# The layer-norm apply after the output projection moved from VectorE to GpSimd

### What is the reference?

```python
x = layernorm(x + attention(x, Wq, Wk, Wv, Wo, bo))
# ffn:
shared = silu(x @ Sg) * (x @ Su) @ Sd
probs = softmax(x @ Wr)                      # 16 experts, top 2 kept in cw
for e in range(16):
    routed += silu(x @ Wg[e]) * (x @ Wu[e]) @ Wd[e] * cw[:, e]
x = layernorm(x + routed + shared)
# layernorm(x) = (x - mean) / sqrt(var + 1e-5)
```

### What was edited?

In `wo_ln1_half` the 16 operations that normalize a block are issued to GpSimd instead of VectorE. They count on the semaphore `pl`, the addition waits for its own multiplication, and the matmul that spreads the next block's scales waits for the last addition of the block before.

```diff
--- before.py
+++ after.py
@@ -703,6 +703,7 @@
 
         def wo_ln1_half(h, a_done):
             xn1_tok = [[None] * NCH for _ in range(NQ)]
+            last_n = [[]]
             last_xt_read = [None]
             wo_last = [None]
             ln_done = {-1: []}
@@ -781,23 +782,25 @@
 
             def rows_norm(q, wo_mm_last):
                 ab_, bb_, sx, sq_last = stats_tok.pop(q)
-                be2, ae = ln_rows_post(ab_, bb_)
+                be2, ae = ln_rows_post(ab_, bb_, extra=last_n[0])
                 n_last = None
                 for mc in range(NCH):
                     rsl = abuf[:, AHI + mc * QT:AHI + (mc + 1) * QT]
-                    P.emit("vector",
-                           lambda e, mc=mc, q=q, rsl=rsl:
-                               e.tensor_tensor(abuf[:, mc * TH + q * QT:mc * TH + (q + 1) * QT],
-                                               rsl, ab2[:, 0:QT], ALU.mult),
-                           deps=[ae, wo_mm_last])
+                    ml = P.emit(
+                        "gpsimd",
+                        lambda e, mc=mc, q=q, rsl=rsl:
+                            e.tensor_tensor(abuf[:, mc * TH + q * QT:mc * TH + (q + 1) * QT],
+                                            rsl, ab2[:, 0:QT], ALU.mult),
+                        deps=[ae, wo_mm_last], inc="pl")
                     xn1_tok[q][mc] = P.emit(
-                        "vector",
+                        "gpsimd",
                         lambda e, mc=mc, q=q:
                             e.tensor_tensor(abuf[:, mc * TH + q * QT:mc * TH + (q + 1) * QT],
                                             abuf[:, mc * TH + q * QT:mc * TH + (q + 1) * QT],
                                             ab2[:, QT:E2], ALU.add),
-                        deps=[be2], inc="dve")
+                        deps=[be2, ml], inc="pl")
                     n_last = xn1_tok[q][mc]
+                last_n[0] = [n_last]
                 ln_done[q] = [sx, sq_last, n_last]
 
             wo_mm_of = {}
```

### Where does the old version spend its time?

The page is one execution under the profiler, slowest core; times in us unless marked ns, Lnnn a source line. Parts: engine busy times, 40 slices in busy tenths (PEclk is TensorE's granted clock), DMA queues, the critical chain, the costliest instruction groups (busy, mean ns, idle before and its releaser), DMA issues.

```text
span 6789.7 us, 78819 instructions; the slowest of 8 cores (6761.4 to 6789.7 us)
## 1 busy us (share of the span) xinstructions
PE 6072.9 (89%) x27000; PEld 2217.2 (33%) x27000; DVE 2475.1 (36%) x3406; ACT 2609.8 (38%) x2903; POOL 735.3 (11%) x691
## 2 busy tenths in 40 slices
PE   6888888888878888888889999999989999999996
PEld 2332233322322222222234444444433444444442
DVE  2333333333532222222434344433432444344435
ACT  2566655576257777777421111111122111111112
POOL 0000000000000000000001222222232222222221
PEclk8998898998889889999899999999999999999997
DMA  4000000000000000000111222222212222221111
GB/s 77 18 7 12 18 18 18 24 7 18 1 30 18 18 18 18 18 13 13 19 48 34 38 38 38 38 38 38 38 44 62 38 38 38 38 38 37 33 25 50
DMA packets 53590, 198.43 MB, mean 29 GB/s; under 512 B 5072, under 2 KB 27728, under 8 KB 36960
## 3 DMA queue, kind: packets, MB, share of 16 engines
q0 software_dynamic: 27648, 140.55, 11.3%
q1 hardware_dynamic: 25280, 44.46, 1.9%
q10 hardware_dynamic: 288, 8.39, 0.3%
HBM read 291.85 MB, written 37.88 MB: 49 GB/s over the span
## 4 chain that ended last, share of the span: by engine, by line
PE 67%; ACT 17%; DVE 7%; issue 6%; DMA 3%; DVEq 0%; ACTq 0%; SPq 0%; POOLq 0%
ACT pt L551 16%; PE psA L1203 15%; PE psS L1150 15%; PE psS L1137 11%; PE psS L528 4%; PE psA L563 4%; PE psV L1137 4%; PE psA L571 3%; PE psS L720 2%; PE psV L310 2%; PE psM L246 1%; DVE recipb L669 1%; DMA wbB<-scr 1%; PE psM L658 1%; PE psM L648 1%
## 5 line engine op out<-in xcount | busy, mean ns | idle before, releaser
L551 ACT ACTIVATE pt<-psS,biasb 128x1024 bf16<-128x1024 f32 x2048 | 2105.1, 1159 | 664.4 <-PE psS L536 627.7
L1158 ACT ACTIVATE sq<-psS 128x512 bf16<-128x512 f32 x432 | 258.0, 597 | 2262.7 <-PE psS L1137 2251.6
L528 PE MATMUL psS<-qtb,wbB 64*128 64x512 bf16 x2048 | 813.9, 403 | 198.7 <-ACT pt L551 86.5
L1164 DVE TENSOR_TENSOR abuf<-psS,sq 128x512 bf16<-128x512 f32 x576 | 398.2, 691 | 1620.8 <-PE psS L1150 1611.6
L563 PE MATMUL psA<-pt,wbA 128*65 128x512 bf16 x2048 | 875.1, 427 | 30.1 <-ACT pt L551 25.1
L536 PE MATMUL psS<-qtb,wbB 64*128 64x512 bf16 x2048 | 833.6, 412 | 0.0
L571 PE MATMUL psA<-pt,wbA 128*65 128x512 bf16 x2048 | 828.9, 405 | 0.0
L1175 POOL TENSOR_TENSOR abuf<-abuf,qtb 128x512 bf16<-128x512 bf16 x512 | 585.5, 1151 | 1519.9 <-DVE abuf L1164 1519.4
L1203 PE MATMUL psA<-abuf,wbB 128*128 128x512 bf16 x2304 | 561.9, 384 | 62.1 <-DVE abuf L1231 25.7
L1203 PE MATMUL psA<-abuf,wbA 128*128 128x512 bf16 x2304 | 549.6, 381 | 20.9 <-ACT abuf L1223 4.7
L528 PEld LDWEIGHTS psS<-qtb,wbB 64*128 64x128 bf16 x2048 | 187.0, 94 | 1157.9 <-issue 1157.9
(11 more groups left out here) (169 smaller groups left out, 5417.0 us busy)
## 6 DMA issues: line engine op xcount, KB each, us to landing
wbA<-moew POOLq DMA_DIRECT2D x54, 1024.0 KB, 7.8
wbB<-moew POOLq DMA_DIRECT2D x54, 1024.0 KB, 8.4
wbA<-attnw POOLq DMA_DIRECT2D x16, 768.0 KB, 7.0
scr<-wbA SPq DMA_DIRECT2D x8, 1040.0 KB, 3.9
xt<-xti POOLq DMA_DIRECT2D x8, 1024.0 KB, 8.7
scr<-wbB SPq DMA_DIRECT2D x8, 1024.0 KB, 3.9
out<-astg SPq DMA_DIRECT2D x16, 512.0 KB, 2.8
wbA<-scr SPq DMA_DIRECT2D x56, 130.0 KB, 2.1
```

The source lines that it names most:

```text
L528: e.matmul(psS[sl][:, 0:QT], kt_v[0:64, j * 128:(j + 1) * 128], qtb[0:64, sl_q * QT:(sl_q + 1) * QT], start=True, stop=True),
L551: e.activation(pt[:, sl * E2:(sl + 1) * E2], psS[j % 2][:, 0:E2], AF.Exp, bias=biasb[:, sl_q:sl_q + 1]),
L1164: e.tensor_tensor(abuf[:, hb + fc * QT:hb + (fc + 1) * QT], up[:, uo:uo + QT], sq[:, :], ALU.mult),
```

### How fast was the old version?

| what | value |
|---|---|
| time, median of 2 runs | 7171.23 us (7085.27 to 7257.19) |
| time of the profiled execution | 6791.26 us |
| its span on the slowest core | 6789.7 us |
| TensorE matmul busy | 6072.9 us (89%) |
| VectorE busy | 2475.1 us (36%) |
| ScalarE busy | 2609.8 us (38%) |
| GpSimd busy | 735.3 us (11%) |
| stretch 1749 to 1915 us, first `wo_ln1_half` | TensorE 127.13 us, VectorE 96.85 us, GpSimd 0.53 us busy, granted clock 0.81 |
| stretch 3300 to 3470 us, second `wo_ln1_half` | TensorE 132.08 us, VectorE 98.16 us, GpSimd 2.64 us busy, granted clock 0.83 |

### What was predicted before the run?

The prediction took the serial normalization chain in the output projection, with GpSimd's in-order weight loads behind it, to set the loss: 74 - 4 + 34 = 104 us on 7171 us, giving 7275 us, range 7150 to 7385.

### Did it help?

Run time went up by 1.4%.

| what | before | after |
|---|---|---|
| time, median | 7156.78 us (10 runs) | 7173.69 us (13 runs) |
| ratio of after to before | 1 | 1.0143, 95% interval 1.0113 to 1.0172 |
| span of the profiled execution, core 6 | 6761.8 us | 6876.8 us |
| GpSimd busy, whole span, slowest core (5 before, 3 after) | 735.3 us | 881.9 us |

The kernel is 1.4% slower. On the span of about 6785 us that is 97 us, with the interval 77 to 117 us. Whatever the kernel, some executions are slower and show a lower granted clock on one die or on both, so the medians, which mix both kinds, do not tell the effect, the ratio is taken from the faster kind, and the stretches are read on cores of a die that was not slowed. Here that is core 6 in both kernels, with a granted clock of 0.94.

The account below looks back on a forecast made before the run.

Parts of the forecast that it names:

- The chain of a block: Output projection with layer norm: 16 serial operations, 8.5 us a block on VectorE, 20.8 us on GpSimd; VectorE has nothing to overlap.
- The waits of 16.3 us: TensorE's waits in the router's product for each normalized piece, 16.3 us read as lying over four blocks.
- 12.3 us per block: Output projection: extra time of a block's normalization on GpSimd, 20.8 us against 8.5 us on VectorE.
- the 0.15 us between operations: Normalization on GpSimd: about 0.15 us assumed between operations, estimated from VectorE's gap, giving 16 x 1.30 = 20.8 us a block.
- the recorded 1.152 us: GpSimd's time for one operation of the same shape and type, taken as the base of the block's 20.8 us.
- the six blocks: Three blocks in each half's output projection pass the slower chain on in full: 6 x 12.3 = 74 us.
- the fourth block of the first half: Runs beside the next attention's projections, where VectorE comes free earlier: about 4 us back.
- The weight loads: First expert's loads stand behind GpSimd's last normalization: first product about 31 us late, second 35 us, about 34 us in all.
- The sum: Whole kernel: 74 - 4 + 34 = 104 us slower, 1.5% of 7171 us, so 7275 us.
- The other side: Freed VectorE lets evictions and statistics run ahead, weight loads hidden: time falls by 6 x 8.5 us to about 7120 us.

### Why was the prediction right, and which term was mis-sized?

The main cause: the 16 operations that normalize a block are one serial chain on which TensorE and VectorE both wait, and GpSimd takes 19.3 us for it where VectorE took 8.5 us. Six of the eight blocks pass this on, 10.1 us each, 61 us of the loss. The second cause is that GpSimd also issues the weight loads, in order, so the first expert's weights were fetched after the last normalization instead of 149 us ahead of their use, 34 us of the loss. With the loads put ahead again, and only the waits added that this needs, the stretch from the second output projection to the first expert product fell from 201.2 to 174.7 us, where the kernel before took 144.3 us. With only the last block of each half left on GpSimd, the first half's stage from the output projection to the next attention was back from 177.4 us at 147.1 us, the value of before.

**The chain of a block.** The prediction said that VectorE had nothing to overlap with its normalization, since TensorE's router product and the next additions both wait for it, so that a slower engine there delays everything. That held: the router's waits in the first stage rose from 16.3 to 45.3 us, and VectorE waited 54.8 us for GpSimd. The waits of 16.3 us were read as lying in four blocks; they lie in three, as only three blocks pass their chain on, and the sum did count three. The size was off: 12.3 us per block were forecast, 10.1 us measured (30.3 us over three blocks). The failed term is the 0.15 us between operations, carried over from VectorE, where it was 0.10 us (6.6 us over 64 operations), and laid on top of the recorded 1.152 us. The starts on GpSimd are 1.29 and 1.11 us apart in turn, 1.20 us on average and not 1.30 us, so the recorded length of one operation reaches past the start of the next. A block takes 19.3 us, not 20.8 us. The Trainium skill, Perfetto Trace Analysis, section "GPSIMD Engine Instruction", advises to time GpSimd's instructions by start-to-start spacing and not by the reported duration; this trace agrees, with additions of 1.15 us that were followed by the next start after 1.11 us. A smaller part was missed too, since 19.3 - 8.5 us would be 10.8 us and not 10.1: the first multiplication on GpSimd starts when the scales are there and does not wait for the shifts, at 3506.97 us in the last block, while VectorE copied the shifts from 3507.60 us on. VectorE, in order, made both copies before its first multiplication. No run separates this part.

**Six blocks, and what comes back.** 74 us were forecast for the six blocks, 61 us came. For the fourth block of the first half, which runs beside the next attention's projections, about 4 us were expected back. From the first query product of that attention to its first exponential it took 36.0 us before and 31.1 us after: 4.9 us back. Whether the attention as a whole kept them is not shown, as its length differs by up to 20 us from core to core.

**The weight loads.** The first expert's first gate product was forecast 31 us late and its first up product 35 us, and 34 us were put into the sum. TensorE stood idle for 26.6 us before the first and 4.6 us before the second, 31.2 us together. Both are less than forecast, because the block was shorter than thought (19.4 us) and the gate weights landed 7.7 us after their issue and not 8 to 9 us. The first expert is 7.0 us longer and not 4.6 us, as TensorE was busy for 2.6 us longer on the same products, at a granted clock of 0.90 against 0.93, which the forecast did not have. So 26.6 and 7.0 us make 34 us, and that this is the forecast number is in part luck: the mechanism was right, its waits were sized some 4 us too long, and the lower clock made up for most of it. With all normalization on VectorE and only the loads made to wait for its end, the stretch up to the first expert product grew by 17.7 us and the first expert by 5.8 us, so this cost exists without any arithmetic on GpSimd.

**The sum.** 104 us were forecast. The terms come to 61 - 5 + 34 = 90 us, the median span of the cores with a granted clock of 0.93 or more rose by 91.6 us, and the ratio gives 97 us with the interval 77 to 117 us. What lies between 90 and 97 us is unassigned, and less than what the attention between the two stages differs by from core to core. The forecast time, 7275 us, added the 104 us to a median of two executions; the measured median is 7173.69 us, 17 us above that of before, in executions that spread from 6881 to 7445 us. Such a spread hides an effect of this size in the medians, and the forecast is better compared with the ratio. The direction and both causes were right, and the growth of a block's chain was forecast at 1.2 times what it came to.

**The other side.** The prediction named one way to a shorter time: that the freed VectorE would let additions and statistics run ahead. It did not happen, because the additions write the buffer that the normalization reads, and so waited for the slower engine, 18.3 us in each of three blocks of the first half.

### What carries over to other kernels?

Busy shares do not say whether work can be moved: VectorE was busy for 36% of the span and GpSimd for 11%, but in the stage concerned VectorE's work was a chain that everything else waited for, and there the time of one operation decided: start to start 1.20 us on GpSimd against 0.53 us on VectorE. Before work goes to an engine, list what that engine issues later in the program, DMAs above all, since they lose their place. A load whose buffer is free early should be issued ahead of computing that waits for data that comes late; in this kernel that gave back 33 us in the two stretches concerned.

### What did the runs show of the hardware that was not expected?

In the first half's last block GpSimd and VectorE worked at the same time, and there GpSimd's operations took longer. The first line is of the kernel before, core 6 (minimum, median and maximum in ns), the others are the timeline of the kernel after, core 6:

```profile
L432 DVE TENSOR_TENSOR sqk<-qtb x64: 401/415/427, 111.7 to 3120.0; 128x512 bf16<-128x512 bf16 x64
...
1940.93 1.15 POOL L798 TENSOR_TENSOR abuf<-abuf,ab 128x512 bf16<-128x512 bf16 x1
...
1941.80 0.56 DVE L432 TENSOR_TENSOR sqk<-qtb 128x512 bf16<-128x512 bf16 x1
1942.04 1.33 POOL L792 TENSOR_TENSOR abuf<-abuf,ab 128x512 bf16<-128x512 bf16 x1
...
1943.51 1.50 POOL L798 TENSOR_TENSOR abuf<-abuf,ab 128x512 bf16<-128x512 bf16 x1
1943.60 0.40 DVE L432 TENSOR_TENSOR sqk<-qtb 128x512 bf16<-128x512 bf16 x1
...
1944.98 1.89 POOL L792 TENSOR_TENSOR abuf<-abuf,ab 128x512 bf16<-128x512 bf16 x1
1945.45 0.40 DVE L432 TENSOR_TENSOR sqk<-qtb 128x512 bf16<-128x512 bf16 x1
```

Four of GpSimd's operations ran beside VectorE's two-input bf16 products (L432) and took 1.33 to 1.89 us instead of 1.15 us, and the whole block 21.3 us (1929.80 to 1951.1) instead of 19.3 us. The Trainium skill, SBUF — State Buffer, section "Who interferes with whom", says that a VectorE instruction with two SBUF inputs contends with a GpSimd instruction that reads SBUF; the trace agrees. The section also says that the issue order, and not the shape of the operation, decides who blocks. The trace bears this out in part. VectorE's first product, at 1941.80 us, fell into a running operation of GpSimd and took 0.56 us, where none of the 64 in the kernel before took over 0.43 us. But the product at 1943.60 us also began after GpSimd's operation, by 0.09 us, and took 0.40 us, and there it was GpSimd's operation that became longer. No run isolates this, and recorded spans of GpSimd are rough.

GpSimd's operation has a part that does not shrink with the width: a multiplication and an addition together take 2.40 us start to start at 512 columns and 1.43 us at 256, which leaves 2 x 1.43 - 2.40 = 0.46 us for the pair at any width, an estimate from these two sizes.
